# Order of the first loads and stores in a four-layer graph network kernel

## What was changed

The first tile's adjacency rows are asked for directly behind `x`, ahead of the small weight loads; the second behind the pad rows of the tables; the third once all rows are normalised. The four stores of `table0` leave the sync engine's queue: ScalarE issues each on its own queue, behind the eight activations that make the quarter.

```diff
+        table0 = tables[0][1:N + 1, :].rearrange("(t p) d -> p t d", p=P)
+
         @block.sync
         def _(sp):
+            def load_adj(t):
+                sp.dma_start(adj_groups[:, t % 3, :, 0:GROUP], adj[t * P:(t + 1) * P, :].rearrange("p (g w) -> p g w", w=GROUP))\
+                    .then_inc(scan_in[t % 3], 16)
+
             for q in range(4):
                 sp.dma_start(xs[:, q * T // 4:(q + 1) * T // 4, :], x_rows[:, q * T // 4:(q + 1) * T // 4, :]).then_inc(x_in[q], 16)
+            load_adj(0)
             for dst, src in ((wq, Wq), (wk, Wk), (wv, Wv), (w1, W1), (w2, W2), (w3, W3)):
                 sp.dma_start(dst[:, :], src).then_inc(weights_in, 16)
...
-            for t in range(3):
-                load_adj(t)
-
             sp.wait_ge(pad_row_ready, 1)
             for layer in range(LAYERS):
                 sp.dma_start(tables[layer][0:1, :], table_pad[:, 0:widths[layer]]).then_inc(pads_in, 16)
-            table0 = tables[0][1:N + 1, :].rearrange("(t p) d -> p t d", p=P)
-            for first in range(0, T, T // 4):
-                end = first + T // 4
-                sp.wait_ge(table0_ready, end)
-                sp.dma_start(table0[:, first:end, :], hs[:, first:end, :]).then_inc(tables_in, 16)
+            load_adj(1)
+            sp.wait_ge(table0_ready, T)
+            load_adj(2)
             for t in range(3, T):
                 sp.wait_ge(searched, t - 2)
                 sp.wait_ge(squares_done, t - 2)
...
                 for t in range(T)[part]:
                     act.activation(hs[:, t, :], xs[:, t, :], ACT.Relu, bias=shift[:, t:t + 1],
                                    scale=rstd[:, t:t + 1]).then_inc(table0_ready, 1)
+                act.wait_ge(table0_ready, (q + 1) * T // 4)
+                act.dma_start(table0[:, part, :], hs[:, part, :]).then_inc(tables_in, 16)
```

More of the change, by code:

```diff
@@ L466, in _ @@
             sp.dma_start(w0_rows[:, :], W2h[0, :].partition_broadcast(P)).then_inc(weights_in, 16)
-            def load_adj(t):
-                sp.dma_start(adj_groups[:, t % 3, :, 0:GROUP], adj[t * P:(t + 1) * P, :].rearrange("p (g w) -> p g w", w=GROUP))\
-                    .then_inc(scan_in[t % 3], 16)
-            for t in range(3):
-                load_adj(t)
             sp.wait_ge(pad_row_ready, 1)
```

## What the kernel has to compute

```python
h = relu(layernorm(x)); x = x + max_over_neighbours(h, adj)             # layer 0: h of the neighbours, max
h = relu(layernorm(x)); x = x + masked_softmax_attention(h, adj, ...)   # layer 1
h = relu(layernorm(x)); x = x + typed_attention(h, adj, W, b)           # layer 2
h = relu(layernorm(x)); x = x + graph_attention(h, adj, W, a)           # layer 3
```

## Baseline

| | |
|---|---|
| time before, median of three | 1360.84 us (1360.64 to 1361.8) |
| profiled execution: its time, its span | 1362.19 us, 1360.4 us |
| busy: PE, DVE, ACT, POOL | 674.4, 952.3, 678.2, 946.7 us |
| gathers of layer 0, L602 (256) | 244.3 us busy, 954 ns each |
| chain of waits, by line, L663 and L602 (both POOL) | 15% and 8% of the span |
| POOL's first scatter, L612 | begins at 375.29 us |

### Its profile

The page is one execution under the profiler, slowest core; times in us unless marked ns, Lnnn a source line. Parts: engine busy times, 40 slices in busy tenths (PEclk is TensorE's granted clock), DMA queues, the critical chain, the costliest instruction groups (busy, mean ns, idle before and its releaser), DMA issues.

```text
span 1360.4 us, 14119 instructions
## 1 busy us (share of the span) xinstructions
PE 674.4 (50%) x3739; PEld 482.4 (35%) x3739; DVE 952.3 (70%) x2690; ACT 678.2 (50%) x1374; POOL 946.7 (70%) x1002
## 2 busy tenths in 40 slices
PE   0000000000000134758888765889888569989963
PEld 0000000000000022446656653566566436667653
DVE  6799869988741431767788884888787836667654
ACT  7534333341030244445766744767667447666741
POOL 1677777777676764777777656777777567777776
PEclk9999999999999999889999987899999779999985
DMA  8988877873148532645544414223233153434221
GB/s 276 336 279 269 282 239 244 282 250 111 42 135 228 114 107 53 238 146 172 177 147 135 140 39 136 84 84 115 84 84 112 42 136 86 116 84 115 53 53 46
DMA packets 101483, 199.57 MB, mean 147 GB/s; under 512 B 18260, under 2 KB 47960, under 8 KB 96792
## 3 DMA queue, kind: packets, MB, share of 16 engines
q1 hardware_dynamic: 68488, 113.26, 24.3%
q0 software_dynamic: 32912, 85.36, 23.6%
HBM read 172.85 MB, written 25.71 MB: 146 GB/s over the span
## 4 chain that ended last, share of the span: by engine, by line
POOL 30%; DVE 22%; issue 17%; PE 11%; DMA 9%; ACT 7%; SPq 2%; POOLq 0%; DVEq 0%; ACTq 0%
POOL adj_groups L663 15%; POOL work L602 8%; DMA work<-table,early_slots 6%; DVE rows L1389 3%; DVE work L1691 3%; PE ps_acc L899 3%; POOL work L642 3%; DVE work L1683 3%; POOL sorted_rows L612 2%; DVE score_s L1667 2%; PE ps_big L872 2%; ACT work L1145 2%; DVE work L1657 2%; POOL out_dram L631 2%; DVE work L1632 2%
## 5 line engine op out<-in xcount | busy, mean ns | idle before, releaser
L663 POOL DMA_INDIRECT adj_groups<-table,rows x516 | 489.7, 949 | 172.5 <-issue 152.1
L602 POOL DMA_INDIRECT work<-table,early_slots x256 | 244.3, 954 | 119.2 <-issue 111.5
L899 PE MATMUL ps_acc<-hs_rows,pT 128*128 128x128 f32 x1728 | 243.0, 286 | 40.9 <-ACT pT L1153 26.4
L899 PEld LDWEIGHTS ps_acc<-hs_rows,pT 128*128 128x128 f32 x1728 | 218.9, 199 | 53.8 <-ACT pT L1153 39.6
L1043 ACT ACTIVATE hT<-adj_groups,minus_half 128x4096 bf16<-128x4096 int32 x32 | 118.7, 3708 | 171.6 <-DMA adj_groups<-in_adj_dram 171.6
L1632 DVE CUSTOM_DVE_ANT_0 work<-ps_big,adj_groups 128x512 f32<-128x512 f32 x216 | 148.1, 686 | 67.2 <-ACT adj_groups L1138 46.1
L1350 DVE FIND_INDEX8 found_at<-ones,adj_groups 128x8 uint32<-128x520 int32 x256 | 176.9, 693 | 0.0
L720 PE MATMUL ps_big<-onehot_b,before_b 128*128 128x400 bf16 x2 | 0.8, 517 | 293.1 <-DVE onehot_b L1420 293.1
L1153 ACT ACTIVATE pT<-ps_big 128x512 f32<-128x512 f32 x216 | 127.7, 591 | 31.9 <-PE ps_big L887 31.6
L887 PEld LDWEIGHTS ps_big<-ident,work 128*128 128x128 f32 x864 | 111.9, 146 | 84.8 <-issue 71.8
L887 PE MATMUL ps_big<-ident,work 128*128 128x128 f32 x864 | 135.3, 281 | 0.0
(11 more groups left out here) (222 smaller groups left out, 1321.1 us busy)
## 6 DMA issues: line engine op xcount, KB each, us to landing
adj_groups<-in_adj_dram SPq DMA_DIRECT2D x32, 2048.0 KB, 9.7
adj_groups<-mask SPq DMA_DIRECT2D x18, 1024.0 KB
mask<-adj_groups SPq DMA_DIRECT2D x9, 1024.0 KB, 4.4
adj_groups<-table,rows POOLq DMA_INDIRECT x516
hs_rows<-table SPq DMA_DIRECT2D x12, 512.0 KB, 6.4
work<-table,early_slots POOLq DMA_INDIRECT x256
rows<-sorted_rows SPq DMA_DIRECT2D x1, 2304.0 KB, 16.0
rows<-in_x_dram SPq DMA_DIRECT2D x4, 512.0 KB, 6.1
```

Source lines behind the costliest of these rows:

```text
L602: pool.indirect_dma_start(early_rows[:, b, k, :], None, tables[0], bass.IndirectOffsetOnAxis(ap=early_slots[:, b, k:k + 1], axis=0))\
L663: pool.indirect_dma_start(gathered[k % 3][:, s * width:(s + 1) * width], None, tables[layer], bass.IndirectOffsetOnAxis(ap=rows[:, t, s:s ...
L899: mm = pe.matmul(ps_acc[:, 0:D], pT[:, g % 2, b * P:(b + 1) * P], hs[:, j, :], start=(j == 0), stop=(j == T - 1))
```

## Timing with the edit

About level: a run takes 0.28% less time than it did.

The changed kernel took 1358.67 us (median of 22 runs, 1354.74 to 1362.86) beside 1362.38 us (22 runs, 1357.69 to 1365.55) for the kernel before on the same chip: ratio 0.9972, 95% interval 0.9963 to 0.9982. That is 3.8 us faster, 2.5 to 5.0 by the interval. Runs of one kernel lie up to 8 us apart, so a difference of some us is read from the trace, at a point ahead of the long last part.

A forecast was written before the change was run, and what follows sets the result against it. GpSimd's gathers were taken to set the pace and VectorE to limit the gain: its two waits removed gave minus 5.1 us, about 1355.7 us, range 1352.0 to 1360.0.

The forecast's parts named there:

- GpSimd's gathers carry the gain: Gather stage up to the first scatter: 256 gathers, about 9.9 us a tile, set the pace; moving their start moves the end.
- the credit to ScalarE's queue: Table stores: issued from ScalarE as each quarter is ready, table in HBM at about 33 us, gathers some 7 us sooner.
- 3 to 4 us ahead of the last quarter: ScalarE's quarters: three store issues with their waits cost 3 to 4 us, so VectorE's search still begins near 23 us.
- VectorE limits the gain: VectorE's search: without waits of 2.89 and 2.19 us it comes 5.1 us sooner, less than the store's 7.
- the sum of 5.1: VectorE's waits for the fourth tile's rows (2.89 us) and first gathers (2.19) both vanish: minus 5.1 us, about 1355.7.
- The way to slower: ScalarE's store issues block 3.8 to 5 us, search begins some 8 us later: 1364 us; slower overall had chance 0.08.
- The prediction's other warning: DMA traffic: the gain shrinks to nothing if adjacency loads and table stores only trade bandwidth; no separate chance given.

## Looking back

### Why the prediction was right in the time and partly wrong in its reasons

**The main cause of the gain is that the first adjacency tile now fills a hole in the DMA traffic.** Before, the DMA engines moved 112 GB/s from 8 to 16 us, and only 22 and then 4 GB/s in the last 4 us of these, as the sync engine issued small weight loads up to 12.4 us and the first tile's rows moved only from about 16 us on; with the tile asked for right behind `x` it was 360. The last store of the table that GpSimd gathers from landed at 34.57 us instead of 39.82, with the same 11.2 to 11.3 MB moved. The gathers began 5.25 us sooner, the first scatter came 5.03 us sooner, and the kernel took 0.9972 of the time before (0.9963 to 0.9982). With this one tile moved and nothing else, the scatter came 3.64 us sooner and the ratio was 0.9981 (0.9967 to 0.9994). With the full change but the gathers held back to 39.80 us, the ratio was 1.0002 (0.9989 to 1.0015).

There is a second way to a part of the gain: with only the third tile asked for behind the stores and the hole left, the scatter came 2.64 us sooner, ratio 0.9983 (0.9970 to 0.9997); its last store landed with 9.4 MB moved. The intervals of the two ratios overlap. The two parts don't add up: with both moves, and all stores on the sync engine, the scatter came 3.52 us sooner. In the full change the bytes speak for the first way, as 11.2 MB had been moved when the last store landed. The full change with the first tile put back behind the weights was not run, so its share there is argued from the bytes.

**Right: GpSimd's gathers carry the gain.** The forecast was that the gathers, some 9.9 us a tile, set the pace of the stage, and that what moves their start moves the end. They ran at the same pace after as before (from the first gather to the scatter 334.4 us before and 334.6 after), and the move of 5.25 us at the first gather was 5.03 at the scatter. Exactly said, what fixes the stage is VectorE's first maximum over gathered rows, which waits for the first tile's gathers: the scatter followed it by 319.9 to 320.3 us in all eight kernels.

**Wrong: the credit to ScalarE's queue.** The step was "the stores now leave from ScalarE as each quarter is ready, so the table should be in HBM at about 33 us". The stores on ScalarE alone made the kernel slower, ratio 1.0017 (1.0005 to 1.0030): the last one took 16.38 us and landed at 40.84, where it had landed at 39.82. The loads alone, with the stores on the sync engine, gave 0.9980 (0.9970 to 0.9990). Only with the first tile early did ScalarE's queue help, as the scatter moved from 371.77 to 370.26 us: it lets the sync engine ask for the third tile at about 24.5 instead of 27.75, and VectorE's wait for that tile fell from 5.45 to 0.52 us. Those 1.5 us are from the traces; the intervals of the two ratios overlap.

**Two of its estimates were off, in opposite directions.** The table was forecast for 33 us and landed at 34.57, so the first gather won 5.25 us and not 7. And "3 to 4 us ahead of the last quarter" was too much for ScalarE's three issues with their waits: an issue took 0.37 to 0.39 us and each quarter 0.56 us with its wait, 1.67 in all (the last square root moved from 18.96 to 20.63), so the search began at 21.25 and not near 23.

**Wrong: "VectorE limits the gain".** It was to limit it at 5.1 us, the sum of two of its waits before, 2.89 us for the fourth tile's rows and 2.19 us for the first gathers, which were both to vanish. In the changed kernel VectorE still waited 1.40 us for the first gathers, so they limited, at 5.2 us. When VectorE's search was begun 2.97 us later, the scatter came only 0.57 later. The first maximum over gathered rows came 5.20 us sooner by other terms: the search began 2.06 us sooner (forecast: not at all), the wait of 2.89 went, one of 0.52 for the third tile came, and the wait for the gathers shrank by 0.79 and not by 2.19 (5.22 us in all). That the sum of 5.1 stood so near the measured 5.03 was luck. The idea of a limit by VectorE has its place all the same: with the loads alone the gathers began at 33.12, VectorE could not follow, and the scatter was at 371.77.

**The end.** The forecast was 1355.7 us from 1360.84, a gain of 5.1, in a range of 1352.0 to 1360.0; measured were 1358.67 beside 1362.38, by the ratio a gain of 3.8 (2.5 to 5.0). In the two traces the lead was 5.02 us when the sorted rows were loaded (420.87 and 415.85 us), 4.99 at the loads of the third layer (825.75 and 820.76), 3.81 at those of the last (1096.57 and 1092.76), and 3.6 in the spans. From first scatter to the end of the span the eight kernels took 985.1 to 989.8 us, though the change touches nothing there, with mean granted clocks of 0.935 to 0.944. So the loss of 1.4 us lies inside what this part varies by; whether some of it is caused by the change stays open.

**The way to slower** was that ScalarE's issues would block for 3.8 to 5 us each. They didn't (0.39 us at most). What went with the slower time when only the stores were moved was another thing, their landing 1.02 us later. The prediction's other warning, that the gain is nothing if the adjacency loads and the stores only trade bandwidth, fits that kernel: from 24 to 32 us its DMA engines moved 394 GB/s, 392 before.

### What to carry to other kernels

Look for a slice early in the kernel in which the DMA engines stand idle while the issuing queue works through small transfers, and put a large load there that is needed anyway: that one moved line gave most of the gain here (3.64 of 5.03 us at the first scatter). Add up what must have been moved before the transfer that others wait for; what stands behind it in the same queue is not in that sum (with the third tile behind the stores the last store landed with 9.4 MB moved, before with 11.3), but what another queue issues meanwhile is (12.7 MB with only the stores on ScalarE's queue). A stage that two engines start together gains only as far as the later of the two, so an earlier start of one is worth checking against the slack of the other (1.40 us here) before more is spent on it.

### What the hardware showed that was not expected

A transfer on its own queue can take longer than one that stands in line. The last 0.5 MB store landed 5.64 us after it had been issued on the sync engine's queue behind three adjacency tiles, and 16.38 us after its issue on ScalarE's queue beside them. The second issue was 9.72 us earlier (24.46 and not 34.18), so the landing was 1.02 us later by the clock.

The Trainium skill, "DMA: Bandwidth & Descriptors", section "Queues, rings and completion order", has each DMA engine take turns between the queues packet by packet; by that a queue of small packets beside one of large ones gets the smaller share of the bytes. The trace agrees with it: with only the stores moved to ScalarE's queue, that queue moved 2409 packets of some 500 bytes in those 16.38 us (1.21 MB, 74 GB/s) and the sync engine's queue 2612 packets of some 2000 bytes (5.27 MB, 322 GB/s). By the profile's count the two queues moved nearly as many packets, and the bytes differ by more than a factor of four. No run here changed the size of a packet, so that the size sets the share is read from this trace and not shown by a test. The same page, section "Issuing engines are not separate DMA queues", says that starting transfers from several engines only saves issue time. The trace agrees that it is the same bandwidth: with only the stores on ScalarE's queue, 394 GB/s from 24 to 32 us against 392 before. But the split also changed the order in which transfers finished: the last store landed at 40.84 us and not at 39.82, and the ratio was 1.0017 (1.0005 to 1.0030).

A blocked issue also told little of a free one: on the sync engine behind the adjacency tiles one of these stores took up to 5.0 us to issue, on ScalarE's queue 0.37.
